# Queries' high and low parts split over 128 rows and placed by transfers, in an attention kernel with exact products

## The edit

The high queries of both heads are written by one ScalarE instruction over 128 rows into `q_hi`, and the low ones by one VectorE subtraction into `q_lo` (one buffer each). Four transfers per pair then put them into `q_both`: the high ones issued between those of the high and of the low keys, the low ones last. The scores wait for all five transfers of their head.

```diff
--- before.py
+++ after.py
@@ -487,7 +487,9 @@
 
         h_in, w_in = keep["h_in"], [keep[f"w_in{s}"] for s in range(2)]
 
+
         q_both = [sb(f"q_both{s}", [P, 2, S], F32R) for s in range(2)]
+        q_hi, q_lo = (sb(f"q_{v}", [P, S], F32R) for v in ("hi", "lo"))
         k_hi, k_lo = ([sb(f"k_{v}{s}", [P, S], F32R) for s in range(2)] for v in ("hi", "lo"))
         k_twice = [sb(f"k_twice{s}", [P, 2, S], F32R) for s in range(2)]
 
@@ -507,7 +509,7 @@
         qk_made = sem("qk_made")
         q_hi_done, q_lo_done = sem("q_hi_done"), sem("q_lo_done")
         k_hi_done, k_lo_done = sem("k_hi_done"), sem("k_lo_done")
-        k_doubled = [[sem(f"k_doubled{s}{u}") for u in range(2)] for s in range(2)]
+        qk_placed = [[sem(f"qk_placed{s}{u}") for u in range(2)] for s in range(2)]
         scored, masked, exped, normed = sem("scored"), sem("masked"), sem("exped"), sem("normed")
         inverted = sem("inverted")
         turned, pt_hi_done, pt_lo_done = sem("turned"), sem("pt_hi_done"), sem("pt_lo_done")
@@ -562,16 +564,22 @@
                 sp.dma_start(f32(h_in[:]), f32(keep["hT"][:, bass.ds(b, 1), :, :].rearrange("p a v n -> p (a v) n"))
                              ).then_inc(keep["h_loaded"], 16)
 
-            def double_keys(pair, s):
+            def place(pair, s):
                 sp.wait_ge(k_hi_done, pair + 1)
 
                 wait(sp, scored, pair * (2 * NT) - 2 * NT + 1)
                 for u in range(2):
                     for copy in range(2):
-                        sp.dma_start(f32(k_twice[s][rows_of(copy), u, :]), f32(k_hi[s][rows_of(u), :])).then_inc(k_doubled[s][u], 16)
+                        sp.dma_start(f32(k_twice[s][rows_of(copy), u, :]), f32(k_hi[s][rows_of(u), :])).then_inc(qk_placed[s][u], 16)
+                sp.wait_ge(q_hi_done, pair + 1)
+                for u in range(2):
+                    sp.dma_start(f32(q_both[s][rows_of(u), u, :]), f32(q_hi[rows_of(u), :])).then_inc(qk_placed[s][u], 16)
                 sp.wait_ge(k_lo_done, pair + 1)
                 for u in range(2):
-                    sp.dma_start(f32(k_pad[s][rows_of(u), u, :]), f32(k_lo[s][rows_of(u), :])).then_inc(k_doubled[s][u], 16)
+                    sp.dma_start(f32(k_pad[s][rows_of(u), u, :]), f32(k_lo[s][rows_of(u), :])).then_inc(qk_placed[s][u], 16)
+                sp.wait_ge(q_lo_done, pair + 1)
+                for u in range(2):
+                    sp.dma_start(f32(q_both[s][rows_of(1 - u), u, :]), f32(q_lo[rows_of(u), :])).then_inc(qk_placed[s][u], 16)
 
             def fill(i):
                 n = FILL_ROWS // TILE
@@ -589,7 +597,7 @@
                 sp.dma_start(dram["weights"][:, bass.ds(i, 1), :, :].rearrange("k n p c -> p (k n) c"),
                              f32(piece_split[:].rearrange("p k v c -> p k (v c)"))).then_inc(piece_stored, 16)
 
-            double_keys(0, 0)
+            place(0, 0)
             records = keep["empty"][:].rearrange("p j c -> p (j c)").unsqueeze(1)
             sp.dma_start(dram["slots"][SPARE:SLOTS, :].rearrange("(p j) c -> p j c", j=HALVES), keep["empty"][:]).then_inc(filled, 16)
             fill(0)
@@ -600,7 +608,7 @@
                     load_weights(i, s)
                     if b is not None and s == 1:
                         load_sequence(b)
-                    double_keys(i * 2 + (s - 1), 1 - s)
+                    place(i * 2 + (s - 1), 1 - s)
                 store_piece(i - 1)
                 load_piece(i)
 
@@ -610,10 +618,10 @@
                 turn(b * SEQ_TURNS, b)
                 with sp.Fori(1, SEQ_TURNS) as j:
                     turn(b * SEQ_TURNS + j)
-            double_keys(2 * TURNS - 1, 1)
+            place(2 * TURNS - 1, 1)
             for s in range(2):
                 for u in range(2):
-                    sp.wait_ge(k_doubled[s][u], TURNS * 48)
+                    sp.wait_ge(qk_placed[s][u], TURNS * 80)
             store_piece(TURNS - 1)
             sp.wait_ge(filled, (TURNS + 1) * 16)
             sp.wait_ge(piece_stored, TURNS * 16)
@@ -670,8 +678,9 @@
                     if k == 0:
                         nc.scalar.activation(k_hi[s][:], proj(0), ACT.Copy).then_inc(k_hi_done, 1)
                     else:
-                        for h in range(2):
-                            nc.scalar.activation(q_both[s][rows_of(h), h, :], proj(1)[rows_of(h), :], ACT.Copy).then_inc(q_hi_done, 1)
+
+                        wait(act, scored, pair * (2 * NT) - NT + 1)
+                        nc.scalar.activation(q_hi[:], proj(1), ACT.Copy).then_inc(q_hi_done, 1)
                 else:
                     act.wait_ge(v_made, pair * 2 + (k + 1))
                     nc.scalar.activation(v_half(v_hi[s], k), proj_v(k), ACT.Copy).then_inc(v_hi_done, 1)
@@ -732,10 +741,8 @@
                     vec.wait_ge(k_hi_done, pair + 1)
                     nc.vector.tensor_tensor(k_lo[s][:], proj(0), f32(k_hi[s][:]), ALU.subtract).then_inc(k_lo_done, 1)
                 elif u == 0:
-                    for h in range(2):
-                        vec.wait_ge(q_hi_done, pair * 2 + (h + 1))
-                        nc.vector.tensor_tensor(q_both[s][rows_of(1 - h), h, :], proj(1)[rows_of(h), :],
-                                                f32(q_both[s][rows_of(h), h, :]), ALU.subtract).then_inc(q_lo_done, 1)
+                    vec.wait_ge(q_hi_done, pair + 1)
+                    nc.vector.tensor_tensor(q_lo[:], proj(1), f32(q_hi[:]), ALU.subtract).then_inc(q_lo_done, 1)
                 else:
                     vec.wait_ge(v_hi_done, pair * 2 + (k + 1))
                     nc.vector.tensor_tensor(v_half(v_lo[s], k), proj_v(k), f32(v_half(v_hi[s], k)),
@@ -818,7 +825,7 @@
                 if k == 0:
                     pe.wait_ge(k_lo_done, pair + 1)
                 else:
-                    pe.wait_ge(q_lo_done, pair * 2 + 2)
+                    pe.wait_ge(q_lo_done, pair + 1)
                 if k == 0:
                     pe.wait_ge(keep["h_loaded"], i // SEQ_TURNS * 16 + 16)
                 w = keep["aw"][:, bass.ds((i % SEQ_TURNS) * 2 + s, 1), 4:8, :].rearrange("p a v n -> p (a v) n")
@@ -832,8 +839,7 @@
                 qt = QT_ORDER[k]
                 at, cols = slice(qt * P, (qt + 1) * P), max(WIDTH[qt], MIN_COLS)
                 if k == 0:
-                    pe.wait_ge(q_lo_done, n + 1)
-                    pe.wait_ge(k_doubled[s][u], i * 48 + 48)
+                    pe.wait_ge(qk_placed[s][u], i * 80 + 80)
                 wait(pe, masked, n * NT + (k - 1))
 
                 nc.tensor.matmul(ps_s[k % 2][:, 0:cols], q_both[s][:, u, at], k_twice[s][:, u, 0:cols], start=True, stop=False)
```

## The program it belongs to

```python
h = _layernorm(x, axis=-1) * (1 + ca) + sa
k = jnp.einsum('ihd,bpd->biph', W_K, h)
q = jnp.einsum('ihd,bpd->biph', W_Q, h)
v = jnp.einsum('ihd,bpd->biph', W_V, h)
scores = jnp.einsum('biph,biqh->biqp', k, q)
scores_masked = scores * causal - 10000000000.0 * (1.0 - causal)
attn = jax.nn.softmax(scores_masked / np.sqrt(dh).astype(np.float32), axis=-1)
z = jnp.einsum('biph,biqp->biqh', v, attn)
out = jnp.einsum('df,bqf->bqd', W_O, z_flat)
```

## The kernel as it stood

| | |
|---|---|
| median of 3 runs | 1092.79 us (1092.77 to 1093.52) |
| profiled execution | 1091.63 us, span 1089.8 us |
| PE busy | 993.1 us (91%) |
| DVE busy | 879.9 us (81%) |
| ACT busy | 818.4 us (75%) |
| POOL busy | 538.0 us (49%) |
| q1, the queue of SyncE's transfers | 147.91 MB, 48.0% of 16 engines |

### Its profile

The page is one execution under the profiler, slowest core; times in us unless marked ns, Lnnn a source line. Parts: engine busy times, 40 slices in busy tenths (PEclk is TensorE's granted clock), DMA queues, the critical chain, the costliest instruction groups (busy, mean ns, idle before and its releaser), DMA issues. The chain is left out here.

```text
span 1089.8 us, 27178 instructions
## 1 busy us (share of the span) xinstructions
PE 993.1 (91%) x6744; PEld 926.9 (85%) x6744; DVE 879.9 (81%) x2560; ACT 818.4 (75%) x2060; POOL 538.0 (49%) x834
## 2 busy tenths in 40 slices
PE   3599999999999999999999999999989959679980
PEld 3379999999999999999999999999968859679980
DVE  5878998989989989889899898998856637557775
ACT  2578888888888888888888888888854518668870
POOL 4234444444544444544445444454424674768881
PEclk9689999999999999999999999999997858989995
DMA  8164544554445545445454454544360139578836
GB/s 180 55 170 126 139 141 119 145 161 129 132 130 139 155 117 153 121 128 169 128 138 141 116 146 143 146 134 111 83 193 21 62 99 279 177 246 276 247 110 231
DMA packets 121566, 159.01 MB, mean 146 GB/s; under 512 B 19835, under 2 KB 75022, under 8 KB 121520
## 3 DMA queue, kind: packets, MB, share of 16 engines
q1 hardware_dynamic: 113712, 147.91, 48.0%
q0 software_dynamic: 4544, 8.47, 2.2%
q10 hardware_dynamic: 3264, 2.10, 0.7%
HBM read 46.26 MB, written 39.13 MB: 78 GB/s over the span
## 5 line engine op out<-in xcount | busy, mean ns | idle before, releaser
L628 POOL TENSOR_SCALAR probs<-probs,inv_sum 128x512 f32<-128x512 f32 (+3 forms) x512 | 266.4, 533 | 394.7 <-DVE inv_sum L751 394.7
L708 ACT ACTIVATE probs<-probs,neg_max 128x512 f32<-128x512 f32 (+3 forms) x512 | 285.2, 567 | 5.3 <-DVE neg_max L766 3.7
L747 DVE TENSOR_TENSOR pt_lo<-ps_probsT,pt_hi 128x896 fp32r<-128x896 f32 (+1 forms) x256 | 207.7, 822 | 63.2 <-ACT pt_hi L687 59.7
L766 DVE CUSTOM_DVE_ANT_0 probs<-ps_scores,mask 128x512 f32<-128x512 f32 (+3 forms) x512 | 238.0, 484 | 12.7 <-PE ps_scores L840 6.2
L687 ACT ACTIVATE pt_hi<-ps_probsT 128x896 fp32r<-128x896 f32 (+1 forms) x256 | 166.6, 703 | 104.9 <-PE ps_probsT L862 104.9
L92 PE MATMUL ps_out<-pt_hi,v_hi 128*128 128x256 f32 (+2 forms) x512 | 166.6, 325 | 2.3 <-DVE pt_lo L747 2.2
L93 PE MATMUL ps_out<-pt_lo,v_hi 128*128 128x256 f32 (+2 forms) x512 | 165.8, 324 | 0.0
L94 PE MATMUL ps_out<-pt_hi,v_lo 128*128 128x256 f32 (+2 forms) x512 | 165.8, 324 | 0.0
L839 PE MATMUL ps_scores<-k_twice,q_both 128*128 128x256 f32 (+2 forms) x512 | 163.6, 331 | 1.5 <-DMA k_pad<-k_lo 1.2
L862 PE MATMUL ps_probsT<-ident,probs 128*128 128x128 f32 x1280 | 160.8, 272 | 0.5 <-POOL probs L628 0.5
L840 PE MATMUL ps_scores<-k_pad,q_both 128*128 128x256 f32 (+2 forms) x512 | 161.1, 325 | 0.0
(11 more groups left out here) (204 smaller groups left out, 2275.2 us busy)
## 6 DMA issues: line engine op xcount, KB each, us to landing
k_twice<-k_hi SPq DMA_DIRECT2D x256, 128.0 KB, 2.4
hT<-split_weights SPq DMA_DIRECT2D x39, 512.0 KB
slots<-empty_records SPq DMA_DIRECT2D x32, 520.0 KB, 3.2
w_in<-aw SPq DMA_DIRECT2D x64, 256.0 KB, 2.6
k_pad<-k_lo SPq DMA_DIRECT2D x128, 128.0 KB, 2.4
split_weights<-weight_split SPq DMA_DIRECT2D x32, 256.0 KB, 2.5
tile_in<-slots SPq DMA_DIRECT2D x39, 130.0 KB, 4.0
h_in<-hT SPq DMA_DIRECT2D x8, 512.0 KB, 3.0
```

The costliest lines, as they stand in the source:

```text
L628: nc.gpsimd.tensor_scalar(probs[u][:, at], probs[u][:, at], inv_sum[:, u, k:k + 1], 1.0, ALU.mult, ALU.mult).then_inc(normed, 1)
L708: nc.scalar.activation(probs[u][:, s_cols(qt)], probs[u][:, s_cols(qt)], ACT.Exp, bias=neg_max[:, u, k:k + 1], scale=-1.0, accum_out=row_s ...
L747: nc.vector.tensor_tensor(pt_lo[:, a:b], ps_pt[:, a:b], f32(pt_hi[:, a:b]), ALU.subtract).then_inc(pt_lo_done, 1)
L766: nc.vector.tensor_tensor_reduce(probs[u][:, s_cols(qt)], ps_s[k % 2][:, 0:WIDTH[qt]], mask[:, S - WIDTH[qt]:S], -SM_SCALE, HUGE, ALU.add, ...
```

## Measured

Change in run time: +14.7%.

The kernel took 1252.76 us (median of 4 runs, 1246.64 to 1265.17), against 1093.15 us before: a ratio of 1.147, 95% interval 1.138 to 1.156. (The ratios here compare the executions of both kernels and can differ in the third decimal from the quotient of the medians.) By the medians that is 159.6 us slower, 2.5 us for each of the 64 pairs of heads. The profiled execution is the longest of the four, 1265.17 us with a span of 1263.4 us.

The account below looks back on a forecast made before the run. The prediction took TensorE to set the pace, with the work removed from VectorE and ScalarE worth nothing. A new wait of 64 x 2.05 = 131 us added to 1092.8 gave 1224 us, range 1195 to 1255.

Parts of the forecast that it names:

- TensorE sets the pace: Attention, 300 to 380 us: TensorE's busy time fills the window at the full granted clock, with VectorE and ScalarE below it.
- the work taken from VectorE and ScalarE is worth nothing: Per pair, a 64-row subtraction of 0.69 us and a 64-row copy leave engines already waiting for TensorE; counted as nothing.
- head 0's low query is the ninth issue: SyncE's line per pair: at about 0.6 us per issue, it is issued at about 342.85 and lands at about 345.25.
- The wait: TensorE before each pair's first scores: some 2.05 us for the low query's transfer, 131 us over 64 pairs.
- the 2.4 us of the sum: Time from a transfer's issue to its landing, read from the first low keys: issued at 340.29, landed at 342.7.
- a lower clock in the gaps: TensorE's clock in the new gaps might fall and add to the time; no size given, range widened upward.
- the weights' load behind the longer line just keeps up: The weights' load behind the placement of queries and keys just about keeps up; no size given, range widened upward.

## Looking back

### Why the prediction had the right cause and too small a sum

The main cause, shown: SyncE issues the ten transfers of a pair in one line at about 0.6 us each, and head 0's low queries, on which the pair's first scores depend, stand ninth; before, the last transfer that these scores needed was the fifth. TensorE, which sets the pace of the attention, waits 2.17 us at every pair, 139 us over 64 pairs. With the same ten transfers issued head by head, so that head 0's last one is again the fifth, the kernel took 1096.17 us, against 1092.43 us for the kernel before beside it; and with the queries made as before but four spare transfers, whose data nothing reads, put ahead of the low keys it took 1254.60 us, as slow as the change (1252.76).

- That TensorE sets the pace was right. Before, it was busy in all of the stretch from 300 to 380 us at the full clock; after, in 70.10 of the 80 us, and what is missing is the wait at the first scores.
- That the work taken from VectorE and ScalarE is worth nothing was right. With the 128-row instructions alone, no transfer of queries and constants in their place in the scores, the kernel took 1093.80 us, against 1092.43 us for the one before beside it.
- That head 0's low query is the ninth issue, about 5.0 us after the first, was right: 349.36 to 354.36 us in the trace, with a median of 2.4 us to land as before. That the issue is what counts, and not the bytes, is shown by the spare transfers ahead of the low keys: four of 64 KB cost as much as four of 128 KB (1256.37 us in a single execution, and 1254.60 us), and two of 256 KB much less (1167.71 us, a single execution).
- The wait was mis-sized a little: 2.05 us per pair was predicted and 2.17 us measured. In the pair of the timeline the scores begin 2.5 us after the ninth issue (354.36 to 356.86) and not the 2.4 us of the sum. That is 8 us of the 29 by which the predicted 1224 us fell short.
- The clock was the larger miss. The prediction named a lower clock in the gaps as a risk, widened its range upward for it, and put it into the sum at nothing. After some of the waits the granted clock is 0.50 (1.2 GHz in place of 2.4), as from 341.63 to 345.00 us, where twelve matmul records fill 3.37 us. In the profiled execution such a stretch begins within 1.6 us of the end of 18 of the 63 waits and costs 1.7 us each time, 31 us in all; before, the granted clock was 1.00 from 100 to 780 us. The other executions have a mean clock alone: span times (1 - granted clock) is an estimate of what the clock takes, 1089.8 x 0.056 = 61 us before, and in the four executions after 1263.4 x 0.073 = 92, 1253.9 x 0.068 = 85, 1248.1 x 0.062 = 77 and 1244.9 x 0.059 = 73 us. That is 12 to 31 us more, 21 on average. With the wait of the profiled execution taken for all four, 139 and 21 make the 160 us measured; in the profiled one, 139 and 31 are 170 of the 173.6 us by which its span is longer. The clock's time spreads over 19 us, as the four executions do (1246.64 to 1265.17 us).
- The Trainium skill describes the same course in "TensorE: Matmul & The Clock Gate", section "HAM oscillation — how this bites in real kernels": a wait for a transfer leaves the array idle, and the next stretch of matmuls starts at the low clock. Its example has this at every wait. The trace here agrees that it happens behind such a wait, but not at every one: it did behind 18 of 63, and after the wait that ended at 356.87 us the clock stayed at 1.00.
- With the wait and the clock together the median came out 2 us below the upper end of the range, 1255 us, and two of the four executions above it: the room left for the clock only just held.
- That the weights' load behind the longer line just keeps up was right: no projection of attention is listed as waiting for it.

The effect of the wait's length on the clock is seen, not isolated. With the low queries written in place and only the high ones moved by transfers (1157.18 us) the waits were 0.95 us long, the granted clock was 1.00 from 100 to 840 us, and the clock's time was 1155.1 x 0.052 = 60 us, as before; with the four spare transfers of 128 KB the waits were 2.25 us long, and it was 1259.1 x 0.068 = 86 us. What picks the waits after which the clock falls stays open, as does the source of the 3.7 us by which the head-by-head order stays above the kernel before.

### What to carry to other kernels

Before work is moved to transfers, place each in the line of the queue that issues it, and compare the landing of the last one that gates the pacing engine with the time at which that engine is ready: here about 0.5 us was spare, and each issue ahead cost 0.6 us. Count issues, not bytes; order them by who needs them first, and merge them where the shapes allow. A wait of the pacing engine may cost more than its own length: here TensorE's clock fell behind 18 of 63 waits, at 1.7 us each time.

### What the runs showed that had not been expected

- In an unbroken line, a transfer between tiles on the chip held SyncE's line for about 0.6 us whether it carried 64, 128 or 256 KB; where SyncE had just waited for data, the issue rows were 0.46 to 0.51 us long. The Trainium skill, in "DMA: Bandwidth & Descriptors", section "Issuing engines are not separate DMA queues", says that issuing from several engines only saves the time to initiate a transfer, "which is usually small relative to the DMA itself". Here the 0.6 us are a quarter of the 2.4 us that a transfer takes to land, and ten in a line, 6.2 us, take longer than a landing: the measurement decides. Whether a second queue would have shortened the line was not tried.
- TensorE's clock halved for 3.37 us behind a wait of 1.9 us in one pair, and not behind a wait of 2.0 us in the next (both by the matmuls' rows); with waits of about 1 us it fell behind none from 100 us on to the end of attention.
